# Layer 1 of a two-layer graph attention kernel: sums per tile of 128 rows, and a 17-row table of the other tiles' sums that a second, adding indirect transfer brings in

### What does this kernel compute?

```python
def _gat(inp, adj_mask, W, a):
    h = jnp.matmul(inp, W)
    f1 = jnp.matmul(h, a[:F_, 0])
    f2 = jnp.matmul(h, a[F_:, 0])
    e = jax.nn.leaky_relu(f1[:, :, None] + f2[:, None, :], 0.2)
    if adj_mask is not None:
        e = jnp.where(adj_mask[None, :, :] > 0, e, NEG_INF)
    att = jax.nn.softmax(e, axis=2)
    return jax.nn.elu(jnp.einsum('bij,bjf->bif', att, h))

# x: 16 batches x 1024 nodes x 256 features, float32
out = relu(x @ mlp1_w + mlp1_b)                        # 256 -> 512
out = elu(_gat(relu(out), None, W_fc, a_fc)) + out     # layer 1: no mask, 512 -> 512
out = relu(out @ mlp2_w + mlp2_b)                      # 512 -> 256
out = elu(_gat(relu(out), adj, W_hand, a_hand)) + out  # layer 2: masked, 256 -> 256
x = layernorm(x + relu(out))
```

### What was edited?

The sums of a tile stay the tile's own: `rest_u` and `rest_v` are gone, every matmul group starts its bank anew, and v goes through the tiles in the same direction as u. Each group waits for the copy of the one before it out of the bank. When all eight tiles of both sums are stored, the last row of each u tile and the first row of each v tile are loaded back from the table (8 partitions each), TensorE multiplies them by a 0/1 matrix `others` into 17 rows, ScalarE copies these out, and they go to a second table `carries`. After each gather of 128 rows, an indirect transfer with an add takes one carry row for each node and adds it into the same buffer. Its index is computed in five small VectorE steps of which one was there before. The orders of steps on all five engines are written anew.

```diff
+    NC = 2 * NT + 1
+    tab_c = nc.dram_tensor("carries", (NC, 2 * R), F32).ap()
+        others = sb("others", [P, 2, NC], F32)
 # SyncE
+            def load_totals(b):
+                for s in ("st_u0", "st_u1", "st_v0", "st_v1"):
+                    w.wait_ge(S[s], 16 * (NT // 2) * (b + 1))
+                us = tab[1:N + 1, :].rearrange("(s p) n -> s p n", p=P)
+                vs = tab[0:N, :].rearrange("(s p) n -> s p n", p=P)
+                sp.dma_start(stag[0:NT, 0, 0, :], us[:, P - 1, 0:R]).then_inc(S["ld_t"], 16)
+                sp.dma_start(stag[0:NT, 1, 0, :], vs[:, 0, R:2 * R]).then_inc(S["ld_t"], 16)
+            def store_carry(b):
+                w.wait_ge(S["c_out"], b + 1)
+                sp.dma_start(tab_c.rearrange("c (w n) -> c w n", w=2), stag[0:NC, :, 1, :]).then_inc(S["st_c"], 16)
 # TensorE
-                    nc.tensor.matmul(pr[:, a, 0:C], mask[:, :], hi[:, c], start=start, stop=False,
-                                     skip_group_check=True)
+                    nc.tensor.matmul(pr[:, a, 0:C], mask[:, :], hi[:, c], start=True, stop=False)
...
             def sums_u(b, s):
+                else:
+                    w.wait_ge(S["u_out"], NT * b + s)
-            def rest_u(b, s):
-                w.wait_ge(S["u_out"], NT * b + s + 1)
-                sums(pair[1], m_gt, scaled[:, 0, s % 2, :], scaled[:, 1, s % 2, :], False).then_inc(S["pe_uc"], 1)
-            def rest_v(b, s):
-                w.wait_ge(S["v_out"], NT * b + s + 1)
-                sums(pair[2], m_lt, scaled[:, 2, s % 2, :], scaled[:, 3, s % 2, :], False).then_inc(S["pe_vc"], 1)
+            def carry(b):
+                w.wait_ge(S["ld_t"], 32 * b + 32)
+                w.wait_ge(S["u_out"], NT * b + NT)
+                w.wait_ge(S["v_out"], NT * b + NT)
+                for d in range(2):
+                    for a in range(2):
+                        mm = nc.tensor.matmul(pair[1 + d][0:NC, a, 0:C], others[0:NT, d, :],
+                                              stag[0:NT, d, 0, a * C:(a + 1) * C], start=True, stop=True)
+                mm.then_inc(S["pe_c"], 1)
...
-                rest_u(i + 3, 0)
-                rest_v(i + 3, 0)
-                sums_u(i + 3, 1)
-                sums_v(i + 3, 1)
+                sums_v(i + 3, 1)
+                sums_u(i + 3, 1)
                 proj2(i + 2, 1)
...
+                sums_v(i + 3, 7)
+                sums_u(i + 3, 7)
+                proj1(i + 4, 1, 0)
                 g2_spread(i + 2)
+                proj1(i + 4, 1, 1)
+                carry(i + 3)
 # VectorE, starts()
+                dve.tensor_scalar(idx3[:, 0, :], sg[:, :], 0.5, float(N // 2 + P - 1), ALU.mult, ALU.add)
+                dve.tensor_scalar(idx3[:, 0, :], idx3[:, 0, :], 7, None, ALU.logical_shift_right)
+                dve.tensor_scalar(idx3[:, 1, :], idx2[:, :], 7, None, ALU.logical_shift_right)
+                dve.tensor_tensor(idx3[:, 2, :], idx3[:, 0, :], idx3[:, 1, :], ALU.add)
 # ScalarE, first in the period's order
+            def carry_evac(b):
+                w.wait_ge(S["pe_c"], b + 1)
+                for d in range(2):
+                    a = act.activation(halves(stag[0:NC, d, 1, :]), pair[1 + d][0:NC, :, 0:C], ACT.Copy)
+                a.then_inc(S["c_out"], 1)
 # GpSimd
+            def gather_carry(b, t):
+                n = NT * b + t
+                w.wait_ge(S["idx3_done"], b + 1)
+                w.wait_ge(S["st_c"], 16 * b + 16)
+                w.wait_ge(S[f"ld_g{n % SG}"], gathers(n % SG, n + 1) - 16)
+                pool.indirect_dma_start(got[:, n % SG, :], None, tab_c,
+                                        bass.IndirectOffsetOnAxis(ap=idx3[:, 2, t:t + 1], axis=0), compute_op=ALU.add)\
+                    .then_inc(S[f"ld_g{n % SG}"], 16)
...
                 gather(i + 2, 4)
+                gather_carry(i + 2, 4)
```

More of the change, by code:

```diff
@@ L177, in gathers @@
         def gathers(i, tiles):
-            return 16 * len(range(i, tiles, SG))
+            return 32 * len(range(i, tiles, SG))
         def gathered(w, b):
@@ L234, in body @@
             def body(i):
+                store_carry(i + 2)
+                store_out(i, 2)
+                load_res(i + 1, 0)
                 store_out(i, 3)
[L236 to L240, removed]
+                load_res(i + 1, 1)
                 load_x(i + 4, 0)
-                load_res(i + 1, 1)
                 load_x(i + 4, 1)
                 store_out(i + 1, 0)
+                load_x(i + 4, 2)
                 load_res(i + 1, 2)
-                load_x(i + 4, 2)
-                store_out(i + 1, 1)
-                load_res(i + 1, 3)
                 load_sorted(i + 3, 0)
@@ L265, in body @@
                 store_u(i + 3, 3)
+                store_v(i + 3, 4)
                 store_u(i + 3, 4)
-                store_v(i + 3, 4)
+                store_v(i + 3, 5)
                 store_u(i + 3, 5)
-                store_v(i + 3, 5)
+                store_v(i + 3, 6)
                 store_u(i + 3, 6)
+                store_v(i + 3, 7)
+                store_u(i + 3, 7)
+                load_totals(i + 3)
             sp.dma_start(w1f[:, :, :], w1.rearrange("(k p) n -> p k n", p=P)).then_inc(S["ld_w0"], 16)
@@ L356, in below, with sums @@
                 mm.then_inc(S["pe_below"], 1)
-            def sums(pr, mask, hi, lo, start):
+            def sums(pr, mask, hi, lo):
                 for a in range(2):
                     c = slice(a * C, (a + 1) * C)
-                    nc.tensor.matmul(pr[:, a, 0:C], mask[:, :], hi[:, c], start=start, stop=False,
-                                     skip_group_check=True)
-                    mm = nc.tensor.matmul(pr[:, a, 0:C], mask[:, :], lo[:, c], start=False, stop=True,
-                                          skip_group_check=True)
+                    nc.tensor.matmul(pr[:, a, 0:C], mask[:, :], hi[:, c], start=True, stop=False)
+                    mm = nc.tensor.matmul(pr[:, a, 0:C], mask[:, :], lo[:, c], start=False, stop=True)
                 return mm
@@ L373, in sums_u @@
                     w.wait_ge(S["idx1_done"], b + 1)
[L374 to L380 removed]
+                else:
+                    w.wait_ge(S["u_out"], NT * b + s)
+                sums(pair[1], m_le, scaled[:, 0, s % 2, :], scaled[:, 1, s % 2, :]).then_inc(S["pe_u"], 1)
             def sums_v(b, s):
@@ L387, in sums_v @@
                     w.wait_ge(S["o2_f"], NQ * b)
-                sums(pair[2], m_ge, scaled[:, 2, s % 2, :], scaled[:, 3, s % 2, :], s == 0).then_inc(S["pe_v"], 1)
-            def rest_v(b, s):
+                else:
+                    w.wait_ge(S["v_out"], NT * b + s)
+                sums(pair[2], m_ge, scaled[:, 2, s % 2, :], scaled[:, 3, s % 2, :]).then_inc(S["pe_v"], 1)
+            def carry(b):
                 if b not in live:
                     return
-                w.wait_ge(S["v_out"], NT * b + s + 1)
-                sums(pair[2], m_lt, scaled[:, 2, s % 2, :], scaled[:, 3, s % 2, :], False).then_inc(S["pe_vc"], 1)
+                w.wait_ge(S["ld_t"], 32 * b + 32)
[6 more added lines that the diff above has]
+                mm.then_inc(S["pe_c"], 1)
             def g_transpose(b, t):
@@ L542, in body @@
                 p_transpose(i + 1, 7, 1)
-                mlp1(i + 4, 1, 1)
+                mlp2(i + 2, 3)
                 agg(i + 1, 7)
                 proj1(i + 4, 0, 0)
+                proj1(i + 4, 0, 1)
+                sums_v(i + 3, 0)
+                sums_u(i + 3, 0)
                 proj2(i + 2, 0)
-                sums_u(i + 3, 0)
-                sums_v(i + 3, 0)
+                sums_v(i + 3, 1)
+                sums_u(i + 3, 1)
                 proj2(i + 2, 1)
-                rest_u(i + 3, 0)
-                rest_v(i + 3, 0)
-                sums_u(i + 3, 1)
-                sums_v(i + 3, 1)
+                sums_v(i + 3, 2)
+                sums_u(i + 3, 2)
                 proj2(i + 2, 2)
[L555 to L558, removed]
+                sums_v(i + 3, 3)
+                sums_u(i + 3, 3)
                 proj2(i + 2, 3)
[L560 to L563, removed]
+                sums_v(i + 3, 4)
+                sums_u(i + 3, 4)
                 proj2(i + 2, 4)
-                rest_u(i + 3, 3)
+                sums_v(i + 3, 5)
                 proj2(i + 2, 5)
-                rest_v(i + 3, 3)
-                sums_u(i + 3, 4)
-                sums_v(i + 3, 4)
+                sums_u(i + 3, 5)
+                sums_v(i + 3, 6)
                 proj2(i + 2, 6)
[L571 to L574, removed]
+                sums_u(i + 3, 6)
                 proj2(i + 2, 7)
[L576 to L580, removed]
+                sums_v(i + 3, 7)
+                sums_u(i + 3, 7)
+                proj1(i + 4, 1, 0)
                 g2_spread(i + 2)
-                rest_v(i + 3, 6)
-                rest_u(i + 3, 6)
-                sums_v(i + 3, 7)
+                proj1(i + 4, 1, 1)
+                carry(i + 3)
             w.wait_ge(S["ld_w0"], 16)
```

(195 more changed lines are left out.)

121 lines of the change are left out of this document (58 added, 63 removed).

### What did one profiled run look like?

How to read it: one execution, slowest core, us unless ns; L and a number is a source line. 1 busy time by engine, 2 the same in 40 slices (tenths; PEclk the granted TensorE clock), 3 DMA queues, 4 the chain that set the end, 5 groups by cost and what they waited for, 6 DMA issues and landing times.

```text
span 1985.8 us, 37792 instructions
## 1 busy us (share of the span) xinstructions
PE 1849.9 (93%) x12736; PEld 1715.1 (86%) x12736; DVE 1567.7 (79%) x3435; ACT 1439.3 (72%) x2657; POOL 376.5 (19%) x442
## 2 busy tenths in 40 slices
PE   5697999999999999999999999999999999998865
PEld 4596999989898999989899998989999898987754
DVE  5264887979788897888889797888979788887855
ACT  1475777878787787878777787877777787776733
POOL 0111121122222112221211212121121212221100
PEclk8898999999999999999999999999999999988989
DMA  5262516153452615344251525435162543515201
GB/s 175 83 201 102 187 62 212 60 187 123 149 173 72 209 57 202 103 161 160 91 195 62 205 91 170 151 107 193 63 209 75 180 139 122 188 55 203 65 21 32
DMA packets 123331, 263.04 MB, mean 132 GB/s; under 512 B 13826, under 2 KB 30978, under 8 KB 123140
## 3 DMA queue, kind: packets, MB, share of 16 engines
q1 hardware_dynamic: 94468, 159.17, 23.8%
q0 software_dynamic: 28672, 101.47, 15.0%
HBM read 142.35 MB, written 118.23 MB: 131 GB/s over the span
## 4 chain that ended last, share of the span: by engine, by line
PE 55%; ACT 23%; issue 9%; DVE 8%; DMA 3%; POOL 1%; SPq 1%; ACTq 0%; POOLq 0%; DVEq 0%
PE pair L472 13%; PE pair L315 7%; PE pair L362 6%; PE pair L364 5%; PE pair L435 5%; PE pair L297 4%; PE pair L299 4%; PE pair L298 4%; PE pair L459 3%; ACT signs L1029 3%; ACT share L1067 2%; ACT eb L1132 2%; ACT share L1070 2%; ACT eb L1134 2%; DVE xb L596 2%
## 5 line engine op out<-in xcount | busy, mean ns | idle before, releaser
L472 PE MATMUL pair<-h,pt 128*128 128x256 f32 x2048 | 470.5, 383 | 0.0
L472 PEld LDWEIGHTS pair<-h,pt 128*128 128x128 f32 x2048 | 382.8, 192 | 50.3
L297 PE MATMUL pair<-wfh,o1h 128*128 128x258 f32 x1024 | 309.7, 302 | 8.9 <-DVE o1f L605 8.3
L298 PE MATMUL pair<-wfl,o1h 128*128 128x258 f32 x1024 | 290.6, 284 | 0.0
L299 PE MATMUL pair<-wfh,o1l 128*128 128x258 f32 x1024 | 290.0, 283 | 0.0
L315 PE MATMUL pair<-xf,w1f 128*128 128x256 f32 x1024 | 251.1, 390 | 15.6 <-DMA xf<-in_xT 12.9
L1284 POOL DMA_INDIRECT got<-sums,idx x128 | 148.1, 1157 | 513.1 <-DMA sums<-share 289.3
L315 PEld LDWEIGHTS pair<-xf,w1f 128*128 128x128 f32 x1024 | 188.9, 194 | 38.1 <-issue 16.3
L297 PEld LDWEIGHTS pair<-wfh,o1h 128*128 128x128 f32 x1024 | 194.1, 190 | 12.7 <-issue 9.8
L1115 ACT ACTIVATE xm<-xm,mn 128x1024 f32<-128x1024 f32 x128 | 146.7, 1146 | 72.8 <-DVE mn L753 72.8
L298 PEld LDWEIGHTS pair<-wfl,o1h 128*128 128x128 f32 x1024 | 195.1, 191 | 1.6
(11 more groups left out here) (132 smaller groups left out, 4641.8 us busy)
## 6 DMA issues: line engine op xcount, KB each, us to landing
sums<-share SPq DMA_DIRECT2D x256, 258.0 KB, 2.2
rows<-sorted_rows SPq DMA_DIRECT2D x128, 258.0 KB, 3.9
xf<-in_xT SPq DMA_DIRECT2D x64, 256.0 KB, 3.5
vb<-in_x SPq DMA_DIRECT2D x64, 256.0 KB, 3.1
out<-vb SPq DMA_DIRECT2D x64, 256.0 KB, 2.4
sorted_rows<-rows,idx POOLq DMA_INDIRECT x128, 2.8
got<-sums,idx POOLq DMA_INDIRECT x128, 5.1
got<-in_adj SPq DMA_DIRECT2D x3, 512.0 KB, 10.9
```

Source lines behind the costliest of these rows:

```text
L297: nc.tensor.matmul(dst, ah_, bh_, start=start, stop=False)
L298: nc.tensor.matmul(dst, ah_, bl_, start=False, stop=False)
L472: mm = nc.tensor.matmul(bank[7][:, 0:O], pt[:, s, (c % 4) * P:(c % 4 + 1) * P], h2[:, c, 0:O], start=c == 0, stop=c == NT - 1)
```

### How long did it take before?

| what | value |
|---|---|
| time, median of 3 | 1984.71 us |
| profiled execution: its own time / its span | 1987.56 / 1985.8 us |
| busy share of the span: PE, DVE, ACT, POOL | 93%, 79%, 72%, 19% |
| granted TensorE clock, share of full speed | 0.976 |
| one period (the chain of waits repeats, 821.47 to 935.88 us) | 114.4 us |
| busy in the stretch 877 to 906 us (29 us, the sums): PE, DVE, ACT | 29.00, 22.51, 22.56 us |
| busy in one period, 791.6 to 906 us: PE, DVE, ACT | 113.18, 96.47, 89.52 us |
| `h2_evac` (L1100), mean of one | 380 ns |
| mean transfer rate of DMA over the span | 132 GB/s |

### Faster or slower?

The kernel now needs 18.3% more time.

The kernel became slower: 2351.42 us (median of 4 runs, 2341.34 to 2354.34) against 1984.65 us, a ratio of 1.1831 (95% interval 1.1789 to 1.1873).

The account below looks back on a forecast made before the run. TensorE was taken to pace the sums stage, with ScalarE becoming its limit after the change. A 63 us gain, less a nearly covered chain at 0 to 2 us a batch, was put at 60 us less: 1925 us, range 1865 to 1995.

Parts of the forecast that it names:

- the landing of an adding transfer: End of the sums stage: 5.1 us for the first adding gather to land, counted with the chain as nearly covered.
- nearly covered, at 0 to 2 us a batch: Chain and adding gather after the sums: overlapped by first plain gathers, earlier end of sums and moved projection work.
- way to a slower kernel: Gathers: two transfers in a row per tile, four buffers for eight tiles; 32 us plus slow adds give 2030 us; slower 0.16.
- a landing and an issue later, about 6 us: Gathers: the second four tiles come about 6 us later; if all reaches TensorE, 16 x (6 - 4) = 32 us.
- The chain through the carry table: End of the sums stage: totals' load, four small matmuls, two copies, a store; about 6 us before the first adding gather.
- The gain of the sums stage: Sums stage: without the complementary matmuls each step shrinks by 0.49 us, 8 x 16 x 0.49 = 63 us.
- ScalarE would limit a step to 2.32 us: Sums stage: ScalarE's work of 0.73 + 0.61 + 0.60 + 0.38 us makes it the limit of a step.
- TensorE needs 1.65 us: Sums stage: TensorE's time for a step without the complementary matmuls, 2.81 - 1.16 us.
- its bound of 130 us: Sums stage: the most that removing the complementary matmuls could save, 7 x 16 x 1.16 us.

### Why was the prediction wrong?

**The main cause: the adds wait for landings one after the other.** The forecast let a batch pay the landing of an adding transfer once, 5.1 us, and counted it with the chain before it as nearly covered, at 0 to 2 us a batch, because the gathers of the first tiles overlap it. Only its way to a slower kernel had more: the second four tiles "a landing and an issue later, about 6 us". That step failed: the landings were taken as overlapping, and they follow one another. GpSimd works through its list in order: the add of a tile stands at its head until that tile's plain gather has landed, 5 to 7 us, and the next tile's gather cannot even be issued behind it. From the third add of a batch to the eighth it took 44 us. With the second transfers kept, but made plain copies into a buffer of their own that nothing waits for, the kernel took 2042.5 us instead of 2351.4: the waiting is worth up to 309 us of a loss of 367 us. Up to, because such a copy also keeps GpSimd busy 0.63 us less than an add, and because the lower clock is in it: the granted clock was 0.905 to 0.916 in the changed kernel, 0.948 to 0.954 with the copies, and what that costs was not separated from the waiting. With the adds kept and only the order on GpSimd changed, so that the first four gathers stand ahead of the adds and each later one ahead of the add of the tile before it, it took 2154.7 us, so 197 us of the waiting come from the order alone. The other 112 us were not taken apart: in them are the landing by which each tile's rows come later, the adds' longer time on GpSimd and the clock.

The Trainium skill, page "DMA: Bandwidth & Descriptors", section "Anatomy of one DMA — SWDGE (gpsimd) path", says that the DMA engines do not wait on semaphores: the sequencer that issues a transfer waits before it sends it. By that rule every transfer listed behind a waiting one is held back. The trace agrees, with 329.9 us of waits of adds for gathers and each later gather issued 0.30 us after the add listed ahead of it, and the reordered kernel agrees with 91.8 us of such waits.

**The chain through the carry table was mis-sized, and it was not covered.** The forecast gave it about 6 us and counted it as nearly hidden, at 0 to 2 us a batch. It is 17.3 us from the start of the sums' last copies to the first add: 2.8 us for the store, 1.6 us for the load of the totals, 2.9 us for the matmuls, two copies, and 6.6 us for the store of 17 rows. From the load on, where the forecast's sum began, it is 12.9 us; the store of 17 rows had been priced at 2.2 us like the transfers of 128 rows, and the matmuls at nothing. With the chain kept and the adds taken out the kernel took 2038.9 us, with both taken out 1951.3 us: the chain costs 88 us, 5.5 us a batch. With the adds there, it costs 102 us: 2351.4 against 2249.2 us with the adds kept and the chain taken out.

**The gain of the sums stage was right in kind, and the term was too small there.** The forecast held that ScalarE would limit a step to 2.32 us, the sum of its four durations, and that TensorE needs 1.65 us. The step became 1.84 us, 0.97 us less and not 0.49. ScalarE does it in that time because its instructions overlap: the two copies of 0.61 us start 0.48 us apart. TensorE fills it too, without a gap in the trace, with 1.16 us for eight matmuls of the sums and 0.68 us for the projection: the first matmul behind the projection takes 0.31 us to the next start and not 0.12, before as after, and the forecast had taken this start out with the complementary matmuls. So the 1.16 us a step on which it set its bound of 130 us could never come out, but 0.97 us, which is 109 us for seven steps in 16 batches. With the table and the adds both taken out, the whole kernel gained only 35 us of these 109. There TensorE was busy 89 us less than before, but idle 47 us more; the cause of that was not tried.

**The direction.** Taken out one after the other, the parts are 35 us won by the shorter sums, 88 us lost by the chain, 4 us by the traffic of the second transfers (no more than the runs of one kernel differ) and 309 us by waiting for them, 366 us more in all. Differences taken in a row always add up to the whole, so that they do so shows nothing. What shows that the parts are nearly independent is that the adds cost about the same without the chain (2249.2 - 1951.3 = 298 us) as with it (2351.4 - 2038.9 = 313 us). The forecast did name the second transfer in a row as the way to a slower kernel, at 2030 us and with a 16% chance of a slower kernel, but put one landing on it where five follow each other.

### What carries over to other kernels?

Before a dependent transfer is added to a queue, write down the queue's new order and ask of every entry what it waits for and what stands behind it: the price of a dependent pair is not one landing, but one landing for each pair that stands in line, unless the independent transfers are issued ahead. To price it, run the same transfers into a buffer that nobody waits for; if the time returns, it is the wait and not the traffic, as long as such a copy keeps the issuing engine as long as the real transfer does. And take ScalarE's cost of a step from the distance of starts in a timeline, as for matmuls, since its recorded durations overlap.

### What did the runs show of the hardware?

A store of 17 partitions, 68.5 KB, takes longer to land than one of 128 partitions and 258 KB: 6.6 us (7.4 us one period later) against 2.3 us. In the kernel with the chain and without adds the store is alone in flight at its end, and there the 16 DMA engines are busy to a share of 0.06, about one engine's part, at 18 GB/s (the stretch, its length, the busy us of PE, PEld, DVE, ACT and POOL, the granted clock, the DMA share and GB/s):

```profile
1054.50:1057.00 2.50, 2.50 (x14) 2.17 (x13) 0.07 (x1) 0.29 (x2) 0.00 (x0) 0.80 0.06 18
```

The Trainium skill, page "DMA: Bandwidth & Descriptors", section "Why a DMA increments its semaphore by 16 and not by 1", says that a transfer is spread over the largest number of engines up to 16 that divides the slowest dimension of both sides. For 17 rows that is one engine; the share of 0.06 agrees. A table of 16 or 32 rows was not tried.

Behind a short wait of TensorE for the totals the granted clock fell. TensorE waited 1.95 us for the load and then ran the eight short matmuls of the carry rows (8 partitions by 17); in the next stretch the granted clock is 0.50, the lower of its two levels (1.2 GHz):

```profile
1068.00:1072.00 4.00, 2.12 (x7) 0.83 (x8) 3.33 (x4) 0.53 (x1) 2.95 (x2) 0.84 0.19 28
1072.00:1076.00 4.00, 4.00 (x10) 2.71 (x9) 1.63 (x3) 2.46 (x5) 1.03 (x2) 0.50 0.88 276
```

The sixteen matmuls of the first MLP that follow take 6.12 us, where eight take 1.89 us from 1090.24 us on, at a granted clock of 1.00. One period later, behind a wait of 1.61 us, the granted clock of the stretch of 1207 to 1211 us is 0.57. Over the whole run a matmul of the first MLP takes 438 ns, with the chain and no adds 423 ns, without the chain 389 ns (no adds) or 396 ns (with adds), and 390 ns in the kernel before: the slower matmuls go with the chain. Whether the wait or the short matmuls bring it on was not tried.
